# Attention and a mixture of experts on one core: Newton roots on VectorE, an earlier count, and 18 products fewer on TensorE

## The diff under test

Batches 1 to 3 get their roots on DVE alone: a first guess from the exponent (the bits of the number, times -0.5, plus a constant), and three Newton steps of three operations. ACT's Sqrt and its table loads go. `count(0)` stands before `score(2)` and `count(1)` before `score(3)` on PE; `keep_busy`, 18 products whose result nobody reads, is gone. On DVE the root of batch 1 now stands before `place(1)`, that of batch 3 before `place(3)`, and the last two `split_w1` stand behind `fill_rows`.

```diff
+    HALVED = 0x5F3759DF
+    STEPS = 3
...
-        inv = sb("inv", [P, N])
-        near = sb("near", [P, N])
-        step = sb("step", [P, 3, N])
+        guess = sb("guess", [P, STEPS, N])
+        step = sb("step", [P, STEPS, 2, N])
...
-        s_inv, s_near, s_step = sem("s_inv"), sem("s_near"), sem("s_step")
+        s_step = sem("s_step")
...
                 at = e * 4 * F
                 nc.scalar.activation(w1[:, at:at + 2 * F], w1_raw[:, e, :], ACT.Copy).then_inc(s_w1hi, 1)
 
-            def root(b):
-
-                act.wait_ge(s_inv, b)
-                nc.scalar.activation(near[:, b * J:(b + 1) * J], inv[:, b * J:(b + 1) * J], ACT.Sqrt).then_inc(s_near, 1)
-
             def normalise(b, blocks=range(J)):
                 act.wait_ge(s_nb2, b + 1)
                 act.wait_ge(s_rstd2, b + 1)
...
             sum_x(3)
             squares(1)
             move_eT(2)
-            nc.scalar.activation(act_warm[:, 1:2], ones[:, 0:1], ACT.Sqrt)
             round_w1(2)
-            root(1)
-            nc.scalar.activation(act_warm[:, 2:3], ones[:, 0:1], ACT.Exp)
             normalise(1)
             squares(2)
             round_w1(3)
             move_xw(3)
             softmax_exp(3)
-            nc.scalar.activation(act_warm[:, 3:4], ones[:, 0:1], ACT.Sqrt)
-            root(2)
             move_eT(3)
             round_w1(4)
             normalise(2)
...
             round_w1(6)
             round_w1(7)
             squares(3)
-            root(3)
-            nc.scalar.activation(act_warm[:, 4:5], ones[:, 0:1], ACT.Silu)
+            nc.scalar.activation(act_warm[:, 1:2], ones[:, 0:1], ACT.Silu)
             normalise(3, range(0, J // 2))
 
             for q in range(-1, PAIRS + 1):
...
                                         chosen.unsqueeze(3).to_broadcast([P, 2, J, E]),
                                         ALU.is_equal).then_inc(s_pick, 1)
 
-            def invert(b):
+            def root(b):
+
+
                 r = slice(b * J, (b + 1) * J)
                 dve.wait_ge(s_ssq, J * (b + 1))
                 nc.vector.tensor_scalar(veps2[:, r], ssq[:, r], float(D) ** -3, EPS, ALU.mult, ALU.add
                                         ).then_inc(s_veps2, 1)
                 dve.wait_ge(s_veps2, b + 1)
-                nc.vector.reciprocal(inv[:, r], veps2[:, r]).then_inc(s_inv, 1)
-
-            def refine(b):
-
-                r = slice(b * J, (b + 1) * J)
-                done = 3 * (b - 1)
-                dve.wait_ge(s_near, b)
-                nc.vector.tensor_tensor(step[:, 0, r], near[:, r], near[:, r], ALU.mult).then_inc(s_step, 1)
-                dve.wait_ge(s_step, done + 1)
-                nc.vector.tensor_tensor(step[:, 1, r], step[:, 0, r], veps2[:, r], ALU.mult).then_inc(s_step, 1)
-                dve.wait_ge(s_step, done + 2)
-                nc.vector.tensor_scalar(step[:, 2, r], step[:, 1, r], -0.5, 1.5, ALU.mult, ALU.add).then_inc(s_step, 1)
-                dve.wait_ge(s_step, done + 3)
-                nc.vector.tensor_tensor(rstd2[:, r], step[:, 2, r], near[:, r], ALU.mult).then_inc(s_rstd2, 1)
+                nc.vector.tensor_scalar(guess[:, 0, r].bitcast(i32), veps2[:, r].bitcast(i32), -0.5, float(HALVED),
+                                        ALU.mult, ALU.add).then_inc(s_step, 1)
+                done = (3 * STEPS) * (b - 1) + 1
+                for i in range(STEPS):
+                    y_old = guess[:, i, r]
+                    y_new = rstd2[:, r] if i == STEPS - 1 else guess[:, i + 1, r]
+                    dve.wait_ge(s_step, done + 3 * i)
+                    nc.vector.scalar_tensor_tensor(out=step[:, i, 0, r], in0=y_old, scalar=-0.5, in1=y_old,
+                                                   op0=ALU.mult, op1=ALU.mult).then_inc(s_step, 1)
+                    dve.wait_ge(s_step, done + 3 * i + 1)
+                    nc.vector.tensor_tensor(step[:, i, 1, r], step[:, i, 0, r], veps2[:, r], ALU.mult
+                                            ).then_inc(s_step, 1)
+                    dve.wait_ge(s_step, done + 3 * i + 2)
+                    nc.vector.scalar_tensor_tensor(out=y_new, in0=step[:, i, 1, r], scalar=1.5, in1=y_old,
+                                                   op0=ALU.add, op1=ALU.mult
+                                                   ).then_inc(s_rstd2 if i == STEPS - 1 else s_step, 1)
 
             def norm_bias(b):
                 r = slice(b * J, (b + 1) * J)
...
             split_w1(1)
             attend(1)
             select(1)
-            invert(1)
+            root(1)
+            norm_bias(1)
             place(1)
-            refine(1)
-            norm_bias(1)
             attend(2)
             select(2)
             scores(3)
             score_max(3)
-            invert(2)
             place(2)
             full_tiles(0)
-            refine(2)
+            root(2)
             norm_bias(2)
             split_w1(2)
             split_w1(3)
...
             attend(3)
             select(3)
             split_w1(5)
-            invert(3)
+            root(3)
+            norm_bias(3)
+            place(3)
+            fill_rows()
             split_w1(6)
             split_w1(7)
-            place(3)
-            fill_rows()
-            refine(3)
-            norm_bias(3)
 
             split_x(0)
             for q in range(PAIRS + 1):
...
                 nc.tensor.transpose(tab_of(g)[:, 0:n], row_col[0:n, g:g + 1], ident[0:n, 0:n])
                 nc.tensor.transpose(tab_of(g)[:, n:2 * n], sums[0:n, g, 1:2], ident[0:n, 0:n]).then_inc(s_tab_ps, 1)
 
-            def keep_busy(n):
-
-                for _ in range(n):
-                    nc.tensor.matmul(xT_ps[:].rearrange("p (j d) -> p j d", d=P), ones_b[:],
-                                     ones_b[:].unsqueeze(1).to_broadcast([P, J, P]), start=True, stop=True)
-
             pe.wait_ge(s_fpack, 16)
             project_keys(0)
             centre_router()
...
             weigh_values(0)
             fold_bias(1)
             score(1)
+            count(0)
             score(2)
-            count(0)
             project_values(1)
             transpose_attn(1)
             weigh_values(1)
             transpose_attn(2)
+            count(1)
             score(3)
             weigh_values(2)
-            count(1)
             count(2)
             transpose_attn(3)
             transpose_tables(0)
             weigh_values(3)
-            keep_busy(10)
             count(3)
-            keep_busy(8)
 
             experts = {}
```

More of the change, by code:

```diff
@@ L138, in xattn_moe_kernel @@
         jumps = sb("jumps", [P, G, 2, SEG])
-        act_warm = sb("act_warm", [P, 5])
+        act_warm = sb("act_warm", [P, 2])
         wq_mean = sb("wq_mean", [D, 1])
```

## The computation

```python
x = x + xattn(layernorm(x), ctx, ctx, Wq, bq, Wk, bk, Wv, bv)      # softmax(q k^T) v
h = layernorm(x)                                                   # eps 1e-5: the second norm
probs = softmax(h @ router_w.T)
topk_w, sel = top_k(probs, 2)
combine = (one_hot(sel, 8) * topk_w[..., None]).sum(axis=1)
u = einsum('td,eid->tei', h, w1)                                   # 8 experts, 2 x 256 wide
y = u[..., 256:] * silu(u[..., :256])
x = x + einsum('tei,ehi,te->th', y, w2, combine)
```

## Baseline

| | before |
|---|---|
| median of 3 runs | 137.87 us |
| profiled execution, its own time | 136.84 us |
| its span in the trace | 135.1 us |
| PE busy | 95.6 us (71%) |
| PE weight loads busy | 75.6 us (56%) |
| DVE busy | 84.6 us (63%) |
| ACT busy | 72.8 us (54%) |
| POOL busy | 80.2 us (59%) |

### Profiler output for the unedited kernel

One profiled execution on the slowest core, in us unless ns is written; L12 is line 12 of the kernel. 1 busy time (PEld: TensorE's weight loads), 2 busy tenths in 40 slices (PEclk: granted clock), 3 DMA queues, 4 the chain that ended last, 5 costly groups with the idle time before them and its releaser, 6 DMA issues. The chain is left out here.

```text
span 135.1 us, 2831 instructions
## 1 busy us (share of the span) xinstructions
PE 95.6 (71%) x560; PEld 75.6 (56%) x560; DVE 84.6 (63%) x348; ACT 72.8 (54%) x200; POOL 80.2 (59%) x105
## 2 busy tenths in 40 slices
PE   1598933982149937988399999999999999860000
PEld 1496922971136404576287788888778888640000
DVE  5459787346989863676466555565955555529632
ACT  4236479498998863824344455454444455517030
POOL 8334737871677787777777566666555556666000
PEclk9999996555555896899999999999999999997555
DMA  2899990110011135535551333333332110593442
GB/s 52 257 327 343 429 406 35 61 57 26 22 59 61 39 89 121 139 105 126 106 143 58 103 93 86 118 101 89 89 97 58 44 37 27 177 272 120 147 183 80
DMA packets 14569, 16.83 MB, mean 125 GB/s; under 512 B 2423, under 2 KB 11208, under 8 KB 14424
## 3 DMA queue, kind: packets, MB, share of 16 engines
q1 hardware_dynamic: 11416, 11.64, 28.8%
q0 software_dynamic: 2272, 4.22, 9.4%
q10 hardware_dynamic: 864, 0.79, 1.9%
HBM read 10.38 MB, written 6.71 MB: 126 GB/s over the span
## 5 line engine op out<-in xcount | busy, mean ns | idle before, releaser
L477 POOL DMA_INDIRECT y_tok<-ob,xt x39 | 38.0, 973 | 21.1 <-DVE ob L1022 13.9
L469 POOL DMA_INDIRECT x_sorted<-xn,slots x32 | 32.1, 1002 | 14.5 <-issue 8.2
L612 ACT ACTIVATE sg<-bank 128x256 f32<-128x256 f32 x39 | 15.0, 385 | 31.8 <-PE bank L1217 31.0
L1235 PE MATMUL bank<-w,yT 128*128 x156 | 22.6, 287 | 3.0 <-issue 1.5
L1235 PEld LDWEIGHTS bank<-w,yT 128*128 128x128 f32 x156 | 18.9, 191 | 9.8 <-issue 9.8
L1014 DVE TENSOR_TENSOR y<-bank,sg 128x256 f32<-128x256 f32 x39 | 16.5, 423 | 12.4 <-PE bank L1226 7.8
L1214 PE MATMUL bank<-w,xhT 128*128 x39 | 19.3, 496 | 1.4 <-ACT xhT L605 0.6
L1217 PE MATMUL bank<-w,xlT 128*128 x39 | 15.8, 405 | 0.0
L1215 PE MATMUL bank<-w,xhT 128*128 x39 | 15.7, 403 | 0.0
L1007 DVE TENSOR_TENSOR xlT<-bank,xhT 128x256 fp32r<-128x256 f32 (+1 forms) x20 | 8.3, 417 | 10.5 <-PE bank L1217 6.9
L619 ACT ACTIVATE yT<-bank 128x512 f32<-128x512 f32 (+1 forms) x20 | 11.8, 588 | 2.5 <-PE bank L1226 1.5
(11 more groups left out here) (171 smaller groups left out, 161.9 us busy)
## 6 DMA issues: line engine op xcount, KB each, us to landing
xt<-x_sorted SPq DMA_DIRECT2D x39, 64.5 KB, 2.0
w_raw<-w_cols SPq DMA_DIRECT2D x4, 512.0 KB, 7.3
w_raw<-y_tok SPq DMA_DIRECT2D x3, 512.0 KB, 6.2
x<-x_rows SPq DMA_DIRECT2D x4, 256.0 KB, 5.1
xT<-x_cols SPq DMA_DIRECT2D x4, 256.0 KB, 5.5
w<-w_cols SPq DMA_DIRECT2D x1, 1024.0 KB, 11.1
out<-res SPq DMA_DIRECT2D x3, 256.0 KB, 3.0
y_tok<-ob,xt POOLq DMA_INDIRECT x39, 2.4
```

What stands on the lines that cost most here:

```text
L469: nc.gpsimd.indirect_dma_start(out=x_sorted, out_offset=bass.IndirectOffsetOnAxis(ap=slots[:, b, i:i + 1], axis=0), in_=xn2[:, b * J + j, ...
L477: nc.gpsimd.indirect_dma_start(out=y_tok, out_offset=bass.IndirectOffsetOnAxis(ap=xt[:, q % NX, i, D:W].bitcast(u32), axis=0), in_=ob[:, q ...
L612: nc.scalar.activation(sg[:, k % NSG, :], h_ps[k % 2][:, 0:F], ACT.Silu).then_inc(s_sg, 1)
L1235: last = nc.tensor.matmul(o_ps[:, i * D:(i + 1) * D], yT[:, q % 2, i, c * P:(c + 1) * P], w2[:, bass.ds(experts[k] * (2 * D) + c * D, D)], ...
```

## On the chip

Change in run time: +1.4%.

The changed kernel takes 139.52 us (median of 10 executions, 138.51 to 140.83) against 137.67 us before (10 executions, 136.59 to 138.75): the ratio is 1.0136, 95% interval 1.0092 to 1.0180, so it is slower by some 1.85 us. Ratios leave disturbed executions out and medians don't, so the two can differ by a per cent, and where they do, the ratio is the one to go by.

The account below looks back on a forecast made before the run. PE's expert stage was taken to set the end, its start held by first-pair rows and VectorE's gate; +2.5 (later gate) +0.5 (half clock) -1.3 (sooner loads), near +1.7 us, took 137.9 to 139.6 us, range 136.8 to 142.0.

Parts of the forecast that it names:

- A dependent small VectorE operation costs 0.20 us, a root 2.2 us.: VectorE's roots: 11 dependent operations at 0.20 us make 2.2 us, where there were six, 1.2 us.
- The last norm's squares end near 48.1 us, PE may go on at 52.8, the start is 2.5 us later.: PE's gate to the expert stage: squares(3) ends near 48.1 instead of 46.25, gate opens about 52.8, term +2.5 us.
- Sooner rows don't help the start.: First pair's x_sorted rows: first load some 2.4 us sooner, the 2.31 us wait goes, but VectorE's gate opens later.
- Leaving out the products costs up to 0.5 us.: Start of PE's expert stage: without keep-busy products it begins at half clock, term +0.5 us at most.
- 1.3 us are given back at the rows of the second group (the second 8 tiles).: PE's 1.49 us wait for rows at 65.59: loads and fills are sooner, so part returns, term -1.3 us.
- The two mis-sized terms: Expert stage: up to +0.5 us for half clock without the products, and -1.3 us given back at the later row wait.

Follow-up runs that it names:

- the third job: The changed kernel, unaltered, run again on one chip beside the kernel before and the versions with 18 and 31 products: 140.67 us, ratio 1.0241.

## Review

### Why the prediction was right

139.6 us were forecast, slower by 1.7; 139.52 were measured, slower by 1.85. The main cause is the one that the forecast named: PE's second stage begins 2.40 us later (first transpose at 52.65 us instead of 50.25). PE waits 5.20 us there for VectorE, in front of whose last two splits of w1, the ones that PE must wait for, a root of eleven dependent operations now stands, and another one further up. With one Newton step where the change has three, the first transpose stood at 50.35 us and the kernel took 137.38 us, 1.0071 of before on the same chip, where the change had been at 1.0136. So this chain carries about half of the slowdown or more. The rest fits the products that were left out, a part that the forecast had not sized rightly. Point by point:

- *A dependent small VectorE operation costs 0.20 us, a root 2.2 us.* Right: the starts are 0.20 us apart and batch 3's root took 2.3 us (47.88 to 50.17). The Trainium skill, "VectorE: DVE Perf Modes", section "The TRN2 errata", has a fixed cost for each instruction and (N+151)/0.96 ns for an fp32 tensor_tensor, checked there on 512 and 2048 elements; an estimate by that formula for four elements is 161 ns. The trace agrees with 0.16 us for each of them.
- *The last norm's squares end near 48.1 us, PE may go on at 52.8, the start is 2.5 us later.* VectorE went on with batch 3's root at 47.88 us, the last split ended at 52.30, and the start was 2.40 us later. Two roots carry it, and with two steps less in each 2.30 us of it went away.
- *Sooner rows don't help the start.* They were sooner (first load at 44.97 us instead of 46.95) and PE did not need them. In the kernel before, with Newton steps for batch 1 alone, the chain was not lengthened and the rows did count: 136.36 us against 137.94, 0.9935 by the ratio.
- *Leaving out the products costs up to 0.5 us.* Mis-sized, as a cost of the first tiles only. In the kernel before without them, 138.16 us against 137.60, the ratio was 1.0020 (0.9972 to 1.0068), not clear of nothing. In the profile of the change the first three tiles cost only 0.10 us more than before (their weight products ended at 58.30 us instead of 55.80, 2.50 us later), since the kernel before too ran its second tile at half clock (0.63 us for a product). Yet in the changed kernel, on one chip, the 18 products put back took 138.07 us against 140.67, and 31 products, which keep PE at work up to the moment when VectorE lets it go on, 137.42 us. By the ratios of the jobs the 18 are worth 0.8 to 1.5%, 1.1 to 2.0 us. Missing from the sum was that PE may fall to half clock again at about 69.6 us, which made one execution 1.05 us longer from the first transpose to the end.
- *1.3 us are given back at the rows of the second group (the second 8 tiles).* Mis-sized the other way. The table that these loads need was written 2.65 us later (62.50 instead of 59.85 us) and the load went out 1.95 us later, as the lines below show: the load queue, which was still at its fills before, gave back 0.7 us, and PE's wait there fell from 1.49 to 0.76 us. What stood at +2.50 us behind the third tile stood at +1.94 there, so some 0.6 us came back.

The load queue of before, 56 to 68 us, and under it that of after:

```profile
56.05 4.46 SPq L316 DMA_DIRECT2D x_sorted<-zeros  x4
61.45 6.03 SPq L354 DMA_DIRECT2D xt<-x_sorted  x6
```

```profile
56.54 1.44 SPq L317 DMA_DIRECT2D x_sorted<-zeros  x2
63.40 3.92 SPq L355 DMA_DIRECT2D xt<-x_sorted  x4
```

The two mis-sized terms lay on opposite sides. In the profiled execution, which had no second fall of the clock, the sum runs +2.40, +0.10, -0.56 and +0.2 on the way to the end, 2.2 us of span against the 1.7 forecast; its own time grew by 3.4 us. So the mechanism of the start was right, and that the size came out within 0.1 us was in part luck.

The parts do not add up singly. The products left out of the kernel before gave 1.0020, the change with the 18 products back 1.0054 and 1.0093, and the whole change 1.0136 to 1.0241; the two belong together, since it is the long wait for VectorE that leaves PE idle. With 31 products the ratio was 1.0012, but that is no proof that the clock was the slowdown: the kernel before was never run with products up to its first transpose, and might have gained by them as well. Open too is by what way the 18 products help. Their profiles start at 52.67 and 51.89 us, no sooner than the change beyond the scatter, one of them at half clock from the first tile, and both lack the wait for the second group's rows, as one of three profiles of the change does: so few can't tell chance from cause. The earlier counts have a share too: with them put back alone the start came 0.65 us sooner, and the ratio was 1.0050 (0.9989 to 1.0112), which does not say how much of the time that is. And some 0.6 us of the slowdown lie outside the traced span.

That ACT lost its table loads shows no gain at the start of the second stage: one took 1.28 us before (the Trainium skill, "ScalarE: Activation LUTs", section "What ACT_TABLE_LOAD costs", says about 1283 ns for the load, and the trace agrees on that part), but ACT's waits for VectorE's bias grew from 2.2 to 5.6 us between 22 and 52 us. The work was moved from an engine with slack to the one that PE waits for.

### What to carry to other kernels

Before work is moved from one engine to another, ask in each stage which of the two the next stage's gate waits for: in batch 1, where VectorE stood idle, the root on VectorE, without ACT's table loads, made the kernel some 0.9 us faster (0.65%), and in batches 2 and 3, where it had hardly any idle time, two steps of each root cost 2.3 us of the start. A dependent chain is priced by its count of operations, 0.20 us each here, not by their four elements. And products that nobody reads are priced together with the idle stretch behind them: here 0.2%, not clear of nothing, in one kernel and 0.8 to 1.5% in its successor, so take them out in a run of their own, in the kernel as it will be.

### What the runs showed of the hardware

The record of the granted clock can't be trusted in every execution. The same tiles of the same kernel, the change, took the same times in two executions (0.63 us for a product behind the first transpose in both), while the record said 1.00 in one and 0.50 in the other. Stretches of the change, its first profile (columns as in the timeline by windows: stretch, busy time of PE, weight loads, DVE, ACT and POOL, granted clock, DMA share, GB/s):

```profile
52.00:54.00 2.00, 0.78 (x3) 0.42 (x3) 0.53 (x2) 0.38 (x1) 1.50 (x2) 1.00 0.49 89
54.00:57.00 3.00, 3.00 (x8) 2.30 (x9) 1.04 (x3) 0.77 (x2) 2.28 (x3) 1.00 0.41 115
```

and the profile of the third job:

```profile
52.00:54.00 2.00, 0.73 (x3) 0.37 (x3) 0.50 (x2) 0.38 (x1) 1.53 (x2) 0.50 0.32 92
54.00:57.00 3.00, 3.00 (x8) 2.35 (x9) 1.09 (x3) 0.77 (x2) 2.25 (x3) 0.50 0.42 113
```

PE did eight products in the 3 us in both. One follows the other after 0.43 us there (54.47 and 54.90 us), and after 0.23 us in the run with 31 products (54.36 and 54.59 us), whose record says 1.00: so both stretches above ran at the half clock, 1.2 GHz, though one is recorded as full. In the timelines 0.63 us for such a product marks the half clock and 0.40 us the full one, 2.4 GHz. So the mean clocks of before and after (0.856 and 0.96) say nothing of the change, and the durations of equal products are the clock to read. The Trainium skill, "TensorE: Matmul & The Clock Gate", section "Seeing it yourself", warns that such recorded events have been seen to be unreliable; these two profiles agree.
